# One bias matmul for all tiles of a bank, and corner weights of four tiles in one product

### What does this kernel compute?

```python
xp = x @ w_in + b_in
h = gelu(batchnorm(depthwise3x3(x) + dw_b))
offset = (h @ w_off + b_off).reshape(N, H, W, 4, 9, 2)
mask = softmax((h @ w_msk + b_msk).reshape(N, H, W, 4, 9))
# 4 groups x 9 points, each the sum of 4 corners of xp (bilinear)
y = dcn_core(xp, offset, mask) @ w_out + b_out
x = x + gamma1 * layer_norm(y, ln1_g, ln1_b)
m = gelu(x @ w_fc1 + b_fc1) @ w_fc2 + b_fc2
x = x + gamma2 * layer_norm(m, ln2_g, ln2_b)
```

### Which lines change?

In four places the bias row is written first, for all tiles of the bank, by one matmul whose moving operand is the bias row repeated; the other matmuls add to it. In "pr" the products that make corner weights take all tiles of the group in one instruction.

```diff
         elif kind == "m":   # step 9
+                e.matmul(m.pc[0:112, :].rearrange("p (t c) -> p t c", c=128), m.ones0[0:1, 0:112], bc(m.rowb, 1, 4), start=True,
+                         stop=False)
                 for t in range(4):
                     for f in range(4):
-                        e.matmul(m.pc[0:112, t * 128:t * 128 + 128], m.lht[f][:, t * 112:t * 112 + 112], m.lfc2[:, f, :],
-                                 start=(f == 0), stop=False)
-                    ins = e.matmul(m.pc[0:112, t * 128:t * 128 + 128], m.ones0[0:1, 0:112], m.rowb, start=False,
-                                   stop=True)
+                        ins = e.matmul(m.pc[0:112, t * 128:t * 128 + 128], m.lht[f][:, t * 112:t * 112 + 112], m.lfc2[:, f, :],
+                                       start=False, stop=(t == 3 and f == 3))
...
         elif kind == "pr" and item[3] == 1:
+            e.matmul(m.r[1][0:n, 0:nt * 108].rearrange("p (t c) -> p t c", c=108), m.ones[0:1, 0:n], bc(m.bom[l], 1, nt),
+                     start=True, stop=False)
             for i in range(nt):
-                e.matmul(m.r[1][0:n, i * 108:i * 108 + 108], m.htc[:, i * 128:i * 128 + n], m.wom[l][:, :], start=True,
-                         stop=False)
-                ins = e.matmul(m.r[1][0:n, i * 108:i * 108 + 108], m.ones[0:1, 0:n], m.bom[l], start=False,
-                               stop=True)
+                ins = e.matmul(m.r[1][0:n, i * 108:i * 108 + 108], m.htc[:, i * 128:i * 128 + n], m.wom[l][:, :], start=False,
+                               stop=(i == nt - 1))
...
                 # "ch" steps 1 and 13: the same, for the two tiles of a pair
...
             elif st in (9, 11):   # "pr" on VectorE
                 for dx in range(2):
                     fx = two((f0, f1)[dx])[:, :, :, 0]
-                    for i in range(0 if half else nt):
-                        ins = e.tensor_tensor(w4[:, i, :, :, 2 * dy + dx], gp(my)[:, i], gp(fx)[:, i], ALU.mult)
+                    if not half:
+                        ins = e.tensor_tensor(w4[:, :, :, :, 2 * dy + dx], gp(my), gp(fx), ALU.mult)
```

More of the change, by code:

```diff
@@ L1378, in tensor_program @@
                     e.wait_ge(s["dg"], 112 * (k + 1))
+                e.matmul(bank[0:n, 0:nt * 128].rearrange("p (t c) -> p t c", c=128), m.ones[0:1, 0:n],
+                         bc(m.row[0:1, 128:256], 1, nt), start=True, stop=False)
                 for i in range(nt):
[L1380 to L1383, removed]
+                    ins = e.matmul(bank[0:n, i * 128:i * 128 + 128], m.yt[:, i * 128:i * 128 + n], m.wout[:, :], start=False,
+                                   stop=(i == nt - 1))
                 ins.then_inc(s["p_r0"], 1)
@@ L1398, in tensor_program @@
                 e.wait_ge(s["f_r0"], 5 * R + 4)
+                e.matmul(bank[0:n, 0:nt * 128].rearrange("p (t c) -> p t c", c=128), m.ones[0:1, 0:n],
+                         bc(m.row[0:1, 256:384], 1, nt), start=True, stop=False)
                 for i in range(nt):
                     for f in range(4):
[L1401 to L1404, removed]
+                        ins = e.matmul(bank[0:n, i * 128:i * 128 + 128], m.ht[:, f, i * n:i * n + n], m.fc2[:, f, :],
+                                       start=False, stop=(i == nt - 1 and f == 3))
                 ins.then_inc(s["p_r0"], 1)
```

### What did one profiled run look like?

One profiled execution on the slowest core, in us unless ns is written; L12 is line 12 of the kernel. 1 busy time (PEld: TensorE's weight loads), 2 busy tenths in 40 slices (PEclk: granted clock), 3 DMA queues, 4 the chain that ended last, 5 costly groups with the idle time before them and its releaser, 6 DMA issues.

```text
span 28893.9 us, 291528 instructions
## 1 busy us (share of the span) xinstructions
PE 22353.6 (77%) x94224; PEld 14447.1 (50%) x94224; DVE 22852.5 (79%) x36206; ACT 12154.5 (42%) x21719; POOL 21557.8 (75%) x21172
## 2 busy tenths in 40 slices
PE   6588788787887888877888788778878787777544
PEld 4455455454554555545545455445545454445443
DVE  2399988999699979998799969997899969995221
ACT  1254445444444445444444444444444444443100
POOL 6777777777777777777777777777777777576767
PEclk7798899898998999888998889889988898888666
DMA  3222132221322222212222132212222222112221
GB/s 79 69 59 69 54 77 65 59 69 54 79 66 56 68 69 64 69 54 67 71 65 69 54 78 60 62 56 75 66 62 63 56 76 58 47 53 73 65 57 53
DMA packets 2410696, 1854.82 MB, mean 64 GB/s; under 512 B 1686547, under 2 KB 2045509, under 8 KB 2409165
## 3 DMA queue, kind: packets, MB, share of 16 engines
q0 software_dynamic: 677376, 1388.62, 17.1%
q1 hardware_dynamic: 1731788, 447.55, 6.9%
HBM read 1569.35 MB, written 265.21 MB: 63 GB/s over the span
## 4 chain that ended last, share of the span: by engine, by line
POOL 63%; issue 21%; PE 7%; DVE 6%; ACT 1%; DMA 1%; SPq 1%; DVEq 0%; POOLq 0%; ACTq 0%
POOL d_g L909 63%; PE d_p L1197 2%; DVE l_wk L1476 1%; DVE l_wk L1497 1%; DVE l_wk L1503 1%; PE l_acc L1183 1%; PE d_pr L1347 1%; DVE d_g L1523 1%; DVE l_wk L1479 1%; PE l_pc L1312 0%; SPq L805 0%; DMA l_wk<-mid 0%; PE d_pr L1336 0%; PE d_pr L1335 0%; DMA d_g<-table,d_idx 0%
## 5 line engine op out<-in xcount | busy, mean ns | idle before, releaser
L909 POOL DMA_INDIRECT d_g<-table,d_idx x21168 | 21557.6, 1018 | 7300.2 <-issue 6436.2
L1197 PE MATMUL d_p<-d_g,c_ident 128*128 128x128 f32 x43200 | 6734.4, 327 | 2711.1 <-DVE d_g L1523 2709.5
L1197 PEld LDWEIGHTS d_p<-d_g,c_ident 128*128 128x128 f32 x43200 | 6503.2, 240 | 3408.7 <-DVE d_g L1523 2926.5
L1183 PE MATMUL l_acc<-l_wk,c_ident 128*128 128x448 f32 x14336 | 6597.3, 585 | 114.2 <-DVE l_yx L1461 102.1
L961 ACT ACTIVATE l_pm<-l_wk,l_a 128x448 f32<-128x448 f32 x3584 | 2282.6, 637 | 8608.2 <-DVE l_wk L1476 8585.1
L1503 DVE TENSOR_TENSOR l_wk<-l_wk,l_pc 128x896 f32<-128x896 f32 x3584 | 3857.3, 1076 | 493.2 <-PE l_pc L1152 254.2
L1497 DVE TENSOR_TENSOR l_wk<-l_wk,l_pb 128x896 f32<-128x896 f32 x3584 | 3836.5, 1070 | 85.9 <-PE l_pb L1152 83.4
L1183 PEld LDWEIGHTS l_acc<-l_wk,c_ident 128*128 128x128 f32 x14336 | 2921.8, 205 | 1827.8 <-issue 1725.8
L1476 DVE TENSOR_TENSOR_SCAN l_wk<-l_pm,l_carry,l_wk 128x448 f32<-128x448 f32 x3072 | 3522.9, 1147 | 1.0
L1523 DVE TENSOR_TENSOR d_g<-d_g,d_wt 128x512 f32<-128x512 f32 (+1 forms) x1385 | 880.4, 690 | 2559.7 <-DMA d_g<-table,d_idx 2559.5
L1523 DVE TENSOR_TENSOR d_g<-d_g,l_pm 128x1536 f32<-128x1536 f32 (+1 forms) x1309 | 2279.8, 1742 | 429.2 <-DMA d_g<-table,d_idx 379.6
(11 more groups left out here) (180 smaller groups left out, 24483.5 us busy)
## 6 DMA issues: line engine op xcount, KB each, us to landing
d_g<-table,d_idx POOLq DMA_INDIRECT x21168
table<-d_pst SPq DMA_DIRECT2D x2376, 64.0 KB
hd<-d_hst SPq DMA_DIRECT2D x168, 224.0 KB
d_htc<-hd SPq DMA_DIRECT2D x144, 256.0 KB
d_xin<-mid SPq DMA_DIRECT2D x112, 224.0 KB, 2.9
mid<-d_xo SPq DMA_DIRECT2D x192, 128.0 KB
d_xres<-mid SPq DMA_DIRECT2D x192, 128.0 KB
d_xin<-in_x SPq DMA_DIRECT2D x56, 224.0 KB, 3.2
```

The source lines that it names most:

```text
L909: e.indirect_dma_start(out=m.g[Q % SLOTS][:, j, :], out_offset=None, in_=m.table[k % 2], in_offset=bass.IndirectOffsetOnAxis(ap=m.idx[G % ...
L1183: ins = e.matmul(m.acc[:, h, 0:448], m.ident[:, :], m.hb[x % 4][:, h, :], start=(n == 0), stop=(n == 15))
L1197: ins = e.matmul(m.p0[:, t % 2 * 128:t % 2 * 128 + 32 * w], m.ident[:, :], m.g[Q % SLOTS][:, w * p:w * p + w, 32 * r:32 * r + 32], start=( ...
```

### How long did it take before?

| | us |
|---|---|
| measured, median of three runs | 28,853.25 |
| the profiled execution's own time, and its span | 28,895.68, 28,893.9 |
| TensorE busy (weight loads apart) | 22,353.6 (77%) |
| VectorE busy | 22,852.5 (79%) |
| ScalarE busy | 12,154.5 (42%) |
| GpSimd busy, all of it gathers | 21,557.6 (75%), 21,168 gathers, 1,018 ns each |
| chain that ended last | GpSimd 63%, issue 21%, TensorE 7%, VectorE 6% |
| bias matmuls L1361, L1382, L1403, L1314 | 331.4, 286.5, 284.3, 106.8 |

### Faster or slower?

The edit saved 0.5% of the run time.

The changed kernel takes 28,706.1 us (median of five runs, 28,697.39 to 28,728.76) against 28,853.25 us before on the same chip: 147 us less, a ratio of 0.995 with a 95% interval of 0.9939 to 0.9961.

A forecast was written before the change was run, and what follows sets the result against it. GpSimd's gather issue was taken as the bound (27,994 us of a 28,894 us span). Gains of 20 us in buffer waits, 10 us in index waits and a few at start and tail made about 33 us: 28,820 us, range 28,730 to 28,885.

The forecast's parts named there:

- GpSimd's issue bounds the kernel: GpSimd issuing 21,168 gathers: 21,557.6 us busy plus 6,436.2 us of its own gaps, 27,994 us of a 28,894 us span.
- the change takes no work from GpSimd: Claim that the change takes work from two engines, VectorE and TensorE, and none from GpSimd.
- a gather's 1,018 ns: Gather time on GpSimd, used with a 305 ns gap to say 529 gathers fit in 700 us.
- No gather waits for these weights: VectorE's corner-weight products: nearly full in the scans, but indices are made before the weights, so no gather waits for them.
- How much VectorE saves: 2,304 products of 36 columns (309.4 us) become 576 of 144, at most 172 us at 298 ns; 137 us or more go.
- the bias matmuls give back 20 us of buffer waits, 10 us of index waits and a few at start and tail: TensorE's four kinds of bias rows: 470 us less estimated; 20 of 270.4 us buffer waits and 10 us index waits return.
- in the stretch from 19,600 to 20,300 us it is TensorE that holds the gathers back: Stretch after a scan: 480 gathers ran in 700 us where 529 fit, waiting for TensorE; some 10 us of its work goes.
- a changed order is a risk: Order computed from altered estimated durations: sums may fall behind; buffer waits up by half would give 28,988 us; slower, chance 0.09.

### Why was the prediction wrong?

The forecast was 28,820 us, 33 us faster and most likely within 0.2%, on the ground that GpSimd's issue of gathers sets the end and that the change takes nothing from GpSimd. Measured were 28,706.1 us, 147 us faster (0.5%), below the 28,730 us at which the stated range began.

**Main cause: the removed instructions, on both engines, with the new order second.** With all of the change's instructions but the order of work of the kernel before, the kernel was 118 us faster (28,745.28 us against 28,863.32 us); with the old instructions in the new order it was 53 us faster. Alone and in the old order, the merged corner products (four products of 36 columns made one of 144) gave 58 us and the merged bias matmuls 69 us. By their 95% intervals the 53, 58 and 69 us are each good to about 30 us and the 118 us to about 40 us; within that they add up, 58 + 69 = 127 for 118 measured together, and 118 + 53 = 171 for 147.

**That GpSimd's issue bounds the kernel: right.** Its gathers and the gaps between them still make 21,475.2 + 6,440.9 = 27,916 us of a span of 28,699.7 us.

**That the change takes no work from GpSimd: this is the step that failed.** It treated a gather's 1,018 ns as fixed. It is not: a gather that runs beside corner products on VectorE takes longer. In the kernel before, 226 gathers start inside a run of eight such products and take 1.27 us on average, where 0.94 us is usual; with the change 142 start inside a run of two merged ones and take 1.00 us. With products merged, four traces have gathers busy for 21,464 us on average, and four traces with unmerged products 21,537 us: 72 us at the very engine that sets the end. The merged products alone made the kernel 58 us faster with the buffer waits unchanged (267.8 us, 270.4 us before). "No gather waits for these weights" was true and beside the point.

The trace of before had shown such a dependence. VectorE runs products of 896 columns of two kinds, with the second input in PSUM (the first two rows) and with both inputs in SBUF (the last two), and they last about as long (busy us, mean ns, idle before):

```profile
L1503 DVE TENSOR_TENSOR l_wk<-l_wk,l_pc 128x896 f32<-128x896 f32 x3584 | 3857.3, 1076 | 493.2 <-PE l_pc L1152 254.2 <-ACT l_carry L940 228.9 <-issue 0.6
L1497 DVE TENSOR_TENSOR l_wk<-l_wk,l_pb 128x896 f32<-128x896 f32 x3584 | 3836.5, 1070 | 85.9 <-PE l_pb L1152 83.4 <-issue 0.7 <-PE l_acc L1183 0.4
L1557 DVE TENSOR_TENSOR l_wk<-l_wk 128x896 f32<-128x896 f32 x224 | 242.7, 1084 | 55.6 <-ACT l_wk L1003 47.3 <-issue 7.7
L1553 DVE TENSOR_TENSOR l_wk<-l_wk 128x896 f32<-128x896 f32 x224 | 242.4, 1082 | 0.2
```

By the start and duration of each instruction, the 3,770 gathers that start during one of the first kind take 946 ns on average, the 389 that start during one of the second kind 1,352 ns. The Trainium skill, in "GPSIMD Engine Reference", section "Key points", says that GpSimd shares its SBUF interfaces with VectorE and contends with instructions that have two SBUF inputs; the trace agrees, 1,352 ns against 946 ns. The corner products are of the second kind: both inputs lie in SBUF. But so do those of the merged ones, beside which gathers lose little, so where the inputs lie does not by itself tell the loss; why the merged products cost gathers so much less is not shown.

**How much VectorE saves: over-estimated.** At least 137 us were to go from the products; 309.4 us became 229.2 us, so 80 us went. The price for 144 columns was taken from a product with a dense result (298 ns); the merged product, whose results lie apart, takes 394 to 401 ns. It mattered little, since VectorE's time alone does not set what gathers lose: with the merged products and two further ones in each step, runs of products last longer than before (349 us against 315 us) and the gathers beside them still lose less (45 us over the usual time, against 76 us).

**That the bias matmuls give back 20 us of buffer waits, 10 us of index waits and a few at start and tail: the path was right in part, the sum too small.** In the old order, buffer waits were 239.0 and 247.6 us in two traces with merged bias rows, and 267.8 to 284.4 us in three with separate ones: some 31 us, for the 20 us forecast. Index and table waits did not fall clear of the spread (585.4 and 587.5 us, against 579.0 to 593.3 us). What follows the last gather took 20.6 to 28.0 us in the three traces with merged rows and 31.6 to 35.5 us in the five with separate ones. Together that is under 45 us, and the kernel was 69 us faster. The gathers of the trace with merged bias rows alone were busy for 27 to 49 us less than in the other traces with unmerged products, but issuing the bias matmuls twice did not lengthen them (21,536.0 us), so this is not shown to be their doing. Where the rest comes from stays open.

That TensorE's time reaches the end by the waits is shown by the opposite run: with every one of these bias matmuls issued twice the kernel took 29,101.26 us, 248 us more; buffer waits rose from 270.4 to 449.0 us, index and table waits from 593.3 to 631.9 us. The price is not even: about 490 us less of TensorE work gained 69 us (21,866.1 us busy against 22,353.6 us), about 750 us more cost 248 us.

**That in the stretch from 19,600 to 20,300 us it is TensorE that holds the gathers back: half of it.** There 480 gathers ran where 529 would fit, and the missing 49, about 65 us, were put down to TensorE alone. The trace of before has 37.0 us of buffer waits in it, and then a wait for indices of 48.3 us, some 39 us of which lie in the stretch. In the changed kernel the buffer waits are 8.4 us, but the wait for indices is 58.2 us, and the stretch gained 7 gathers only.

**That a changed order is a risk: named, but with the wrong sign.** It was put down only as the way to a slower kernel, by longer buffer waits. With the old instructions in the new order these waits fell from 270.4 to 166.8 us, index and table waits rose from 593.3 to 623.7 us, and 53 us were gained. The forecast had no term for a gain of this kind. That the order came out better and not worse was luck as far as the rows read before can tell, and what in it shortens the buffer waits stays open: the places of the work, or the choice of weights copied to PSUM, which goes with it.

### What carries over to other kernels?

When an engine's issue sets the end, ask what stretches its instructions before calling their price fixed: compare their mean beside one kind of neighbour with the mean beside another, in the trace at hand. Here splitting work that no gather waited for, on an engine that was not the bound, cost the kernel 58 us. Where the order of work is computed from estimated durations, any change of instruction is also a change of order; hold the order fixed in one run and change it alone in another before crediting either.

### What was not expected of the hardware?

- Merging four products of 36 columns into one of 144 leaves the number of columns as it was, and the gathers beside them lose 17 us in place of 76 us over their usual time. With two further products of 144 columns for every two merged ones, twice the columns of before in half its instructions, they lose 45 us.
- A VectorE product of 144 columns takes 394 to 402 ns if it writes runs of nine elements 64 bytes apart, and 299 to 303 ns if all lie 8 bytes apart. Whether the distance or the short runs cost the time is not separated. From the run with the further products (line, shape, busy us, mean ns):

```profile
L1747 DVE TENSOR_TENSOR d_wt<-d_my,d_cc 128x144 f32<-128x144 f32 x288 | 115.8, 402 | 0.0
L1747 DVE TENSOR_TENSOR d_wt<-d_my,d_f 128x144 f32<-128x144 f32 x288 | 114.5, 398 | 0.0
L1743 DVE TENSOR_TENSOR d_rr<-d_my,d_cc 128x144 f32<-128x144 f32 x288 | 87.3, 303 | 0.0
L1743 DVE TENSOR_TENSOR d_rr<-d_my,d_f 128x144 f32<-128x144 f32 x288 | 86.0, 299 | 1.9
```
